# Attention folded to one matrix a batch, logits in their own PSUM bank, and the dense steps reordered

## What was changed

Q is no longer formed. The host passes Wq untransposed, VectorE folds the query bias into it once, and for each batch TensorE multiplies it by the masked `kvm` (`fold_query`); VectorE adds the identity matrix (`add_identity`), and `attend` multiplies h, which is now stored transposed with one added to every element, by that one matrix. The result is attention plus residual in PSUM (`ps_z`). ScalarE normalises it from there (`normalise_z`) where it copied Q, and VectorE multiplies by gamma and adds in one operation each over both token tiles.

The logits get a PSUM bank of their own, and `gate` no longer waits for the mask. K and V are projected one step ahead, in two halves with `fold_query` between them. The lists of all engines are in a new order. GpSimd scatters the rows of batch s-4 at the start of step s, once `fold_query` of that step is done, and the second weight of batch s-3 moves from GpSimd to VectorE. The rest of the diff renames banks in the expert phase, makes the identity, and lets the first steps start one earlier.

```diff
         ps_kv = ps("ps_kv", [P, 2 * D])
-        ps_q = [ps(f"ps_q{n}", [P, 512]) for n in range(KC)]
+        ps_w = ps("ps_w", [P, KC, D])
         ps_mg = ps("ps_mg", [P, 512])
-        ps_att = ps("ps_att", [P, NT, D])
+        ps_z = ps("ps_z", [P, NT, D])
+        ps_logits = ps("ps_logits", [P, 512])
         ps_h2t = ps("ps_h2t", [P, KC, NT, P])
         ps_rank = ps("ps_rank", [P, 512])
         ktv = ps_mg[:, 0:D]
-        logits = ps_mg[:, D:D + NT * E].rearrange("p (t e) -> p t e", e=E)
+        logits = ps_logits[:, 0:NT * E].rearrange("p (t e) -> p t e", e=E)
         rank = ps_rank[:, 0:NT * 2 * E].rearrange("p (t c e) -> p t c e", t=NT, e=E)
 
         ps_rt = [ps_ht, ps_h2t] + [b[:].rearrange("p (t c n) -> p t c n", t=2, c=KC) for b in (ps_mg, ps_rank)]
-        ps_y = [ps_att] + [b[:].rearrange("p (t d) -> p t d", t=2) for b in (ps_q[1], ps_kv, ps_q[0])]
+        ps_y = [ps_z] + [b[:].rearrange("p (t d) -> p t d", t=2) for b in (ps_logits, ps_kv)] + [ps_w]
+        ps_flat = ps_w[:].rearrange("p c d -> p (c d)")
         YB = len(ps_y)
-        ps_fold = ps_ht[:].rearrange("p c t n -> p (c t n)")
...
+            def project_kv(s, c):
+                if c == 0:
+                    pe.wait_ge(s_crest, s.times(1, 1))
+                    if s.i is not None or s.c >= 1:
+                        pe.wait_ge(s_kv, (s - 1).times(1, 1))
+                    elif s.c == 0:
+                        pe.wait_ge(s_wkvr, 1)
+                head, rest = c_head[:, s.buf(2), c, :], c_rest[:, s.buf(2), c, :]
+                pe.matmul(ps_kv[0:SC, :], head, wkv_head[:, c, :], start=(c == 0), stop=False)
+                pe.matmul(ps_kv[0:SC, :], head, wkv_rest[:, c, :], start=False, stop=False)
+                pe.matmul(ps_kv[0:SC, :], rest, wkv_head[:, c, :], start=False, stop=False)
+                if c == KC - 1:
+                    if s.i is None and s.c == 0:
+                        pe.wait_ge(s_kvb, 16)
+                    pe.matmul(ps_kv[0:SC, :], ones_bf[:, 0:SC], bkv_rows[:], start=False, stop=True).then_inc(s_pkv, 1)
+
+            def fold_query(b):
+                if b.i is None and b.c == 0:
+                    pe.wait_ge(s_wqf, 1)
                 pe.wait_ge(s_m, b.times(1, 1))
                 if b.i is not None or b.c >= 1:
-                    pe.wait_ge(s_att, (b - 1).times(1, 1))
+                    pe.wait_ge(s_fw, (b - 1).times(1, 1))
+                for m in range(KC):
+                    for c in range(KC):
+                        mm = pe.matmul(ps_w[:, m, c * P:(c + 1) * P], wq[:, c, m * P:(m + 1) * P], kvm[:, c, :],
+                                       start=True, stop=True)
+                mm.then_inc(s_pw, 1)
+
+            def attend(b):
+                pe.wait_ge(s_ht, b.times(1, 1))
+                pe.wait_ge(s_fw, b.times(1, 1))
+                if b.i is not None or b.c >= 1:
+                    pe.wait_ge(s_u, (b - 1).times(1, 1))
                 for t in range(NT):
                     for c in range(KC):
-                        mm = pe.matmul(ps_att[:, t, c * P:(c + 1) * P], q_t[:, c, t, :], kvm[:, c, :],
-                                       start=True, stop=True)
-                mm.then_inc(s_patt, 1)
+                        mm = pe.matmul(ps_z[:, t, :], h_t[:, c, t, :], folded[:, c, :],
+                                       start=(c == 0), stop=(c == KC - 1))
+                mm.then_inc(s_pz, 1)
...
             def multiply_ktv(b):
                 pe.wait_ge(s_kv, b.times(1, 1))
-                if b.i is not None or b.c >= 3:
-                    pe.wait_ge(s_sc, (b - 3).times(1, 1))
...
-            def project_q(b, dc):
-                if dc == 0:
-                    if b.i is None and b.c == 0:
-                        pe.wait_ge(s_w[2], 32)
-                    pe.wait_ge(s_ht, b.times(1, 1))
-                if b.i is not None or b.c >= 1:
-                    pe.wait_ge(s_q, (b - 1).times(2, dc + 1))
-                for c in range(KC):
-                    mm = pe.matmul(ps_q[dc][:, 0:S], wq[:, c, dc * P:(dc + 1) * P], h_t[:, c, :, :],
-                                   start=(c == 0), stop=(c == KC - 1))
-                mm.then_inc(s_pq, 1)
...
             def gate(b):
                 pe.wait_ge(s_h2t, b.times(1, 1))
-                pe.wait_ge(s_m, (b + 2).times(1, 1) if (b + 2).exists() else NB)
-                if b.i is None and b.c >= NB - 2:
-                    pe.wait_ge(s_sc, b.c)
-                elif b.i is None and b.c == 0:
+                if b.i is not None or b.c >= 1:
+                    pe.wait_ge(s_sc, (b - 1).times(1, 1))
+                elif b.c == 0:
...
             def step(s):
-                if (s - 1).exists():
-                    attend(s - 1)
+                nxt = s + 1
                 if s.exists():
                     transpose_h(s)
-                    project_kv(s)
-                    project_q(s, 0)
-                if (s - 3).exists():
-                    rank_tokens(s - 3)
+                    multiply_ktv(s)
+                if nxt.exists():
+                    project_kv(nxt, 0)
+                if s.exists():
+                    fold_query(s)
+                if nxt.exists():
+                    project_kv(nxt, 1)
                 if (s - 2).exists():
                     transpose_h2(s - 2)
                 if s.exists():
-                    multiply_ktv(s)
-                    project_q(s, 1)
+                    attend(s)
                 if s.i is None and s.c == 1:
                     sum_gate_columns(s)
                 if s.i is None and s.c >= 2:
                     for n in pieces(s.c - 2, 1):
                         sum_columns(n, s)
+                if (s - 3).exists():
+                    rank_tokens(s - 3)
                 if (s - 2).exists():
                     gate(s - 2)
 
-            dense_steps(pe, step, 0, NB + 3)
+            dense_steps(pe, step, -1, NB + 3)
             close_ranks(Batch(None, NB - 1)).then_inc(s_end, 1)
...
-            def copy_q(b, dc):
-                act.wait_ge(s_pq, b.times(2, dc + 1))
-                if dc == 0 and (b.i is not None or b.c >= 1):
-                    act.wait_ge(s_patt, (b - 1).times(1, 1))
-                if b.i is None and b.c == 0:
-                    act.wait_ge(s_w[2], 32)
-                act.activation(q_t[:, dc, :, :].rearrange("p t n -> p (t n)"), ps_q[dc][:, 0:S], ACT.Identity,
-                               bias=bq_sb[:, dc:dc + 1]).then_inc(s_q, 1)
+                act.activation(rstd[:, n, b.buf(4), :], lnv[:, n, :], ACT.Exp, scale=-0.5).then_inc(s_rstd[n], 1)
+
+            def normalise_z(b):
+                act.wait_ge(s_nmr[1], b.times(1, 1))
+                act.wait_ge(s_pz, b.times(1, 1))
+                if b.i is not None or b.c >= 1:
+                    act.wait_ge(s_x1, (b - 1).times(1, 1))
+                for t in range(NT):
+                    a = act.activation(scaled[:, t, :], ps_z[:, t, :], ACT.Identity,
+                                       bias=nmr[:, 1, t:t + 1], scale=rstd[:, 1, b.buf(4), t:t + 1])
+                a.then_inc(s_u, 1)
...
             def copy_h_t(b):
                 act.wait_ge(s_pht, b.times(1, 1))
                 if b.i is not None or b.c >= 1:
-                    act.wait_ge(s_pq, (b - 1).times(2, 2))
-                act.activation(h_t[:], ps_ht[:], ACT.Copy).then_inc(s_ht, 1)
...
             def step(s):
                 p, b, f, nxt = s - 1, s - 2, s - 3, s + 1
-                if b.exists():
-                    inverse_root(2, b)
                 if s.exists():
                     copy_h_t(s)
-                if b.exists():
-                    shift_of_x1(b)
-                    shift_x1(b)
+                if p.exists():
+                    inverse_root(1, p)
                 if nxt.exists():
                     inverse_root(0, nxt)
-                if s.exists():
-                    copy_kv(s)
+                if p.exists():
+                    normalise_z(p)
                 if f.exists():
                     gate_exps(f)
-                if p.exists():
-                    inverse_root(1, p)
+                if nxt.exists():
+                    copy_kv(nxt)
                 if b.exists():
                     copy_h2_t(b)
-                if s.exists():
-                    copy_q(s, 0)
-                    copy_q(s, 1)
                 if nxt.exists():
                     normalise_x(nxt)
-                if (s + 2).exists():
-                    context_head(s + 2)
+                if p.exists():
+                    inverse_root(2, p)
+                    shift_of_x1(p)
+                    shift_x1(p)
+                if (s + 3).exists():
+                    context_head(s + 3)
...
-            def add_attention(b):
-                dve.wait_ge(s_patt, b.times(1, 1))
-                dve.wait_ge(s_h, b.times(1, 1))
-                dve.tensor_tensor(att[:], ps_att[:], h[:, b.buf(4)], ALU.add).then_inc(s_att, 1)
...
```

(208 more changed lines are left out.)

38 lines of the change are left out of this document (17 added, 21 removed).

## What the kernel has to compute

```python
# x (64, 256, 256), ctx (64, 120, 256); 16 heads of 16; 16 experts, top 2
h = layernorm(x)                                   # 64 batches of 256 tokens
q = h @ Wq.T + bq; k = ctx @ Wk.T + bk; v = ctx @ Wv.T + bv     # per head
kv = einsum('bthd,bthe->bhde', k, v)               # no softmax in this attention
att = einsum('bqhd,bhde->bqhe', q, kv) * scale
x = x + (layernorm(att + h) * gamma + beta)        # x1
h2 = layernorm(x)
logits = einsum('bsh,eh->bse', h2, gate_w)         # softmax, top 2 of 16 experts
x = x + sum over the two experts of weight * relu(h2 @ expert_w[e].T + expert_b[e])
```

## The kernel as it stood

| quantity | value |
|---|---|
| time, median of 3 runs | 1073.56 us (1073.37 to 1078.41) |
| the profiled execution's own time | 1074.04 us |
| its span in the trace | 1072.3 us |
| busy over the span: PE, DVE, ACT, POOL | 81%, 65%, 57%, 55% |
| mean granted TensorE clock | 0.899 of full speed |

### Its profile

One profiled execution on the slowest core, in us unless ns is written; L12 is line 12 of the kernel. 1 busy time (PEld: TensorE's weight loads), 2 busy tenths in 40 slices (PEclk: granted clock), 3 DMA queues, 4 the chain that ended last, 5 costly groups with the idle time before them and its releaser, 6 DMA issues.

```text
span 1072.3 us, 23261 instructions
## 1 busy us (share of the span) xinstructions
PE 863.8 (81%) x5549; PEld 734.9 (69%) x5550; DVE 694.7 (65%) x2867; ACT 606.9 (57%) x1722; POOL 585.7 (55%) x704
## 2 busy tenths in 40 slices
PE   5999898998888989999858777677776777777773
PEld 4777677777777777777637667666664677667772
DVE  5888998898888898889935555444552434434441
ACT  4877887887878787788714433333342434434431
POOL 3367655555555555555525555555653565566554
PEclk9999999999999999999868877888888988788887
DMA  6326456555546555455156766666656877677661
GB/s 193 133 75 191 148 171 209 169 174 181 189 168 206 171 183 197 164 200 181 42 171 207 236 221 229 230 230 230 231 199 197 297 261 245 205 251 240 224 224 69
DMA packets 138513, 207.50 MB, mean 194 GB/s; under 512 B 39718, under 2 KB 75049, under 8 KB 138185
## 3 DMA queue, kind: packets, MB, share of 16 engines
q1 hardware_dynamic: 113740, 131.56, 39.1%
q0 software_dynamic: 24448, 74.14, 18.6%
q10 hardware_dynamic: 256, 1.08, 0.3%
HBM read 89.91 MB, written 118.97 MB: 195 GB/s over the span
## 4 chain that ended last, share of the span: by engine, by line
PE 52%; another core or an unknown queue 14%; issue 12%; DVE 8%; ACT 6%; SPq 3%; DMA 3%; POOL 1%; ACTq 0%; DVEq 0%; POOLq 0%
PE ps_mg L697 7%; PE ps_q L709 6%; PE ps_mg L731 5%; PE ps_att L675 5%; PE ps_h2t L719 3%; PE ps_kv L663 2%; PE ps_q L830 2%; PE ps_kv L664 2%; PE ps_kv L665 2%; PE ps_ht L689 2%; PE ps_q L832 2%; DVE kvm L1123 2%; PE ps_q L831 2%; DVE row_rest L1301 2%
## 5 line engine op out<-in xcount | busy, mean ns | idle before, releaser
L638 POOL DMA_INDIRECT bins<-row_in,put_at x143 | 140.3, 981 | 128.8 <-DVE row_in L1328 89.9
L638 POOL DMA_INDIRECT out_rows<-xh,put_at x143 | 144.2, 1009 | 104.6 <-DVE xh L1333 65.8
L623 POOL DMA_INDIRECT bins<-rows x128 | 131.8, 1030 | 75.9 <-POOL rows L616 50.3
L709 PE MATMUL ps_q<-h_t,wq 128*128 128x256 f32 x512 | 135.2, 387 | 8.6 <-ACT h_t L935 6.9
L1328 DVE SCALAR_TENSOR_TENSOR row_in<-row_in 128x256 f32<-128x256 f32 x144 | 63.1, 479 | 116.2 <-ACT row_in L995 108.1
L581 POOL TENSOR_TENSOR c_rest<-c_sb,c_head 128x240 fp32r<-128x240 f32 x64 | 44.3, 692 | 164.1 <-ACT c_head L867 89.0
L830 PE MATMUL ps_q<-we_head,row_head 128*128 x288 | 99.7, 346 | 30.4 <-DVE row_rest L1301 21.3
L709 PEld LDWEIGHTS ps_q<-h_t,wq 128*128 128x128 f32 x512 | 93.4, 194 | 26.8 <-issue 11.1
L731 PEld LDWEIGHTS ps_mg<-wg_centred,h_t 128*128 128x128 f32 x512 | 64.7, 196 | 53.0 <-issue 46.6
L831 PE MATMUL ps_q<-we_head,row_rest 128*128 x288 | 91.7, 318 | 8.0 <-issue 7.9
L876 ACT ACTIVATE lnv<-mv,eps 128x2 f32<-128x2 f32 x192 | 55.3, 288 | 70.3 <-DVE mv L1038 68.3
(11 more groups left out here) (180 smaller groups left out, 2630.6 us busy)
## 6 DMA issues: line engine op xcount, KB each, us to landing
bins<-zeros SPq DMA_DIRECT2D x48, 768.0 KB
row_in<-bins SPq DMA_DIRECT2D x128, 260.0 KB
row_in<-bins SPq DMA_DIRECT2D x160, 132.0 KB
xh<-in_x SPq DMA_DIRECT2D x64, 256.0 KB
c_sb<-in_ctx_t SPq DMA_DIRECT2D x64, 120.0 KB
we<-in_we_t SPq DMA_DIRECT2D x8, 512.0 KB, 6.8
bins<-row_in,put_at POOLq DMA_INDIRECT x143
out_rows<-xh,put_at POOLq DMA_INDIRECT x143
```

Of the source, the lines that this page charges most:

```text
L623: pool.indirect_dma_start(out=bins[0], in_=r[:, t, :], out_offset=bass.IndirectOffsetOnAxis(ap=r[:, t, POS_COL:POS_COL + 1].bitcast(I32), ...
L638: pool.indirect_dma_start(out=bins[1] if k == 0 else out, in_=row_in[:, t, :] if k == 0 else y[:, t, :], out_offset=bass.IndirectOffsetOnA ...
L709: mm = pe.matmul(ps_q[dc][:, 0:S], wq[:, c, dc * P:(dc + 1) * P], h_t[:, c, :, :], start=(c == 0), stop=(c == KC - 1))
```

## Timing with the edit

Slower: a run takes 5.6% more time than it did.

The change made the kernel slower: 1135.07 us, median of 10 runs (1131.76 to 1136.42), against 1073.86 us before; the ratio is 1.0563, 95% interval 1.0542 to 1.0584. The profiled execution took 1127.57 us, less than any of these ten; its span is 1125.8 us.

The account below looks back on a forecast made before the run. TensorE was taken to bound the dense part; removing the logits' wait, 0.56 us a step, could bring at most some 36 us over 64 steps (about 1038 us). Counting 20 us as won, it predicted 1053 us, between 1033 and 1078.

Parts of the forecast that it names:

- TensorE's work unchanged: Dense step on TensorE: Q's eight passes of 256 columns and attention's eight of 128 become fold's eight of 128, attention's eight of 256.
- The wait of the logits as something to be won: Dense part: logits stop waiting for the mask of K times V; 0.56 us a step, at most some 36 us.
- The new ring: Dense step: mask, fold, identity, attention, statistics, next mask alternate between VectorE and TensorE; VectorE must be on time twice a step.
- The sizes of the operations: VectorE, dense step: identity 0.68 us, scaling and finishing at most 0.68 each, two small added operations of the 0.19 us kind.
- The saving on scaling and finishing: VectorE, dense step: each goes from two operations of 0.48 us to one of at most 0.68, saving up to about 0.6.
- The slow case: Dense part: VectorE makes the fold wait 0.8 us every step, about 1088 us; chance of slower by over 0.5%: 0.16.

## Afterwards

### Why the prediction was wrong

The prediction was 1053 us, between 1033 and 1078, faster with a chance of 0.71; the kernel went from 1073.86 to 1135.07 us.

**The main cause.** The new order closes a ring through the lists of VectorE and ScalarE, x1 to next x1, that takes 8.64 us where a dense step took 7.74. ScalarE's order made most of the extra length: the context head and the copy of the transposed h stand between the second norm of one batch and the inverse roots that VectorE waits for. With only those two operations moved within ScalarE's list, and all else of the change kept, the kernel took 1087.19 us: 48 of the 61 us came back, and the median step was 7.77 us. With the context head alone moved it took 1115.27 us. VectorE's order counts too: with its score gaps and indices moved ahead of its waits for ScalarE, and nothing of ScalarE's, it took 1114.24 us, 21 fewer. That the ordinary step with both moves is as long as that of the kernel before is a coincidence: it is still the ring from x1 to x1, where the old step ran through TensorE's list and the mask.

**TensorE's work unchanged: right.** Fold and attention took what Q and attention had taken; TensorE was busy for 863.7 us in all, against 863.8.

**The wait of the logits as something to be won: this step failed.** The prediction read 0.56 us a step, in which the logits waited for the mask, as time that TensorE would gain, up to 36 us. That TensorE bounded the kernel before, with this wait in its path, was right: its chain in an ordinary step holds nothing but TensorE's list and the mask. But with only the logits moved to another bank in the kernel before, so that they waited for the first copy of Q instead, it took 1069.53 us, 4.6 us less. Six steps of the loop then took about 7.0 us. Most others stayed at 7.7, and those read in its chain view were held by that copy or by the rest of the context, which GpSimd makes after VectorE's x1 or ScalarE's context head. The prediction had no wait through ScalarE's or GpSimd's list so close behind the one that it took away.

**The new ring: seen, but with the wrong members; this step failed too, and 48 of the 61 us go to it.** The prediction named mask, fold, identity, attention, statistics, and so put ScalarE's list at nothing. The chain of an ordinary step shows the fold and the attention outside the ring. ScalarE holds 3.8 of the 8.64 us (403.69 to 407.48). Moving the normalising of the attention to ScalarE put the inverse root of that norm early in both lists, ahead of work that had not needed it; before, VectorE scaled without it and needed it only for x1.

**The sizes of the operations: right but for one saving, and they did not decide.** Identity and the two wide operations measured 0.69 us each, against 0.68 estimated. The saving on scaling and finishing was sized too high: two such operations of 0.48 us overlap and took 0.88 us together before (20.2 us over 23 batches), so the two pairs saved about 0.4 us a step and not up to 0.6. VectorE's busy time in the whole kernel did not fall, though; it rose from 694.7 to 706.5 us, and ScalarE's from 606.9 to 630.9 (a normalising takes 0.55 us where a copy of Q took 0.47, the copy of h 0.67 instead of 0.58). That is 0.2 and 0.4 us a step. With 144.16 us over some 20 steps VectorE is busy for about 7.2 us a step; the sum of an engine's work bounds the step from below, and here the ring lay about 1.4 us above it.

**The slow case: its wait came, but it did not set the step.** It had the fold waiting 0.8 us for the mask in every step, 1088 us. The fold waited 21.2 us in 180, about 1 us a step, and the attention 11.2 us more for ScalarE. But the fold is no link of the ring, and with the two operations of ScalarE moved it still waited 14.1 us while the step was 7.77 us.

**What stays open.** With the two operations moved the kernel is still 1.3% slower than before (interval 1.0% to 1.7%), though its ordinary step is the same. From the first mask to the last it needs 516.9 us (21.55 to 538.49) against 506.7, 10.2 us more. By the masks, 3.2 of these lie in the first twelve steps (108.4 against 105.2), 2.1 in the five at a loop's end (50.4 against 48.2), 2.0 in the last four, and 1.9 in one step of 9.67 us, about which the granted clock was 0.50 (324 to 330 us); and from the last mask to the expert phase 36.6 us against 31.9. What causes each of these no run showed. Whether the folded form could beat the old one in a better order wasn't tried.

### What to carry to other kernels

When every engine runs an in-order list, do not add up work per engine: follow one value once around, from the operation to the same operation a step later, through every list that it waits in, and count whatever stands ahead of it there. An operation that waits for nothing of the ring belongs where its engine is idle, not between two links; two such moves were worth 48 us here. Before a wait is booked as a gain, look what its engine would wait for next, and how much later that wait ends: here 0.7 us a step was there to be won, and other waits stood so close behind that only six steps of the loop won it.

### What the runs showed of the hardware

The dense loop is unrolled by eight steps, and at its end VectorE stands idle for 2.1 to 2.5 us with nothing in the profile to wait for ("issue"), before and after. A step at the loop's end took 9.2 to 10.0 us before and 10.9 to 11.2 us after, and TensorE idled there for 1.5 to 1.9 us before and 3.2 to 3.5 us after, as for 3.35 us to 416.51. The windows view of the kernel after around it:

```profile
404.00:413.00 9.00, 7.54 (x52) 5.98 (x50) 7.44 (x37) 7.02 (x23) 4.39 (x6) 1.00 0.46 162
413.20:416.40 3.20, 0.00 (x0) 0.00 (x0) 1.03 (x4) 2.04 (x6) 0.22 (x2) 1.00 0.47 161
...
418.00:420.00 2.00, 2.00 (x7) 1.37 (x7) 1.48 (x9) 0.79 (x3) 0.82 (x1) 0.50 0.20 42
420.00:424.00 4.00, 4.00 (x34) 3.70 (x33) 3.84 (x16) 2.88 (x8) 2.98 (x4) 0.97 0.19 68
```

After that pause the mean granted clock between 418 and 420 us was 0.50, the lower of its two levels (1.2 GHz), and 0.97 over the next four microseconds; the eight fold passes took 1.84 us instead of 1.16. The kernel before does the same at some of its loop ends. After a pause of 1.73 us (to 440.28):

```profile
442.00:444.00 2.00, 2.00 (x9) 1.71 (x8) 1.66 (x8) 1.77 (x6) 0.00 (x0) 0.50 0.57 171
```

After pauses of 1.61 us (to 313.38) and 1.51 us (to 376.74) it stayed at 1.00 for the next four microseconds. In the kernel with both moves it stayed at 1.00 after a pause of 2.76 us (to 195.12) and was 0.50 after one of 2.72 us (324 to 330). So in these traces the length of the pause alone does not tell whether the clock falls.

In the kernel before with the logits apart, the mask began 0.23 us after the recorded end of K times V in one step (413.83 to 414.06) and 0.94 us after it in the other (406.13 to 407.07), with the same records ahead of both. The Trainium skill, Perfetto Trace Analysis, section "Summary: the profiler window per engine type", says that TensorE's reported end is an estimate and that the semaphore's way is not in the profile; these two steps agree with that as far as they go, and what makes the signal late is not shown.
